# Global context block: 1 MB transfers of one channel half by 2048 columns in place of both halves by 1024

**Profiler page.** One profiled execution on the slowest core, in us unless ns is written; L12 is line 12 of the kernel. 1 busy time (PEld: TensorE's weight loads), 2 busy tenths in 40 slices (PEclk: granted clock), 3 DMA queues, 4 the chain that ended last, 5 costly groups with the idle time before them and its releaser, 6 DMA issues.

```text
span 1470.8 us, 9724 instructions
## 1 busy us (share of the span) xinstructions
PE 1046.5 (71%) x2204; PEld 428.0 (29%) x2204; DVE 939.1 (64%) x1701; ACT 828.2 (56%) x1025; POOL 0.7 (0%) x6
## 2 busy tenths in 40 slices
PE   9897778777777777677677767766766767667650
PEld 4443223232323232232233222222222222223220
DVE  6987777677767766566656665556555556556660
ACT  2386757666666656555455554554554555555552
POOL 0000000000000000000000000000000000000000
PEclk9999999999999989989998998999999899999875
DMA  9889999999999999999999999999999999999989
GB/s 361 331 313 421 421 419 421 420 420 420 421 421 421 421 395 342 323 365 359 362 362 355 347 336 331 339 333 325 343 338 327 337 331 333 337 330 366 365 317 393
DMA packets 140551, 537.65 MB, mean 366 GB/s; under 512 B 8912, under 2 KB 9168, under 8 KB 140496
## 3 DMA queue, kind: packets, MB, share of 16 engines
q1 hardware_dynamic: 139952, 536.91, 98.5%
q10 hardware_dynamic: 544, 0.26, 0.1%
HBM read 268.70 MB, written 268.44 MB: 365 GB/s over the span
## 4 chain that ended last, share of the span: by engine, by line
DMA 87%; DVE 5%; SPq 3%; ACT 1%; issue 1%; PE 1%; ACTq 0%; DVEq 0%
DMA out_dram<-xs 85%; DVE products L308 3%; SPq L141 2%; DVE logits L301 2%; DMA xs<-in_x_dram 2%; ACT xs L262 1%; PE logits L208 1%; PE mapped L219 0%; SPq L152 0%; ACTq L49 0%; ACT weights L256 0%; DVE w2T L295 0%; DVE weighted L321 0%; SPq L164 0%; SPq L162 0%
## 5 line engine op out<-in xcount | busy, mean ns | idle before, releaser
L208 PE MATMUL logits<-xs,neg_w 128*128 128x512 f32 x2048 | 1024.4, 651 | 345.9 <-DMA xs<-in_x_dram 316.3
L208 PEld LDWEIGHTS logits<-xs,neg_w 128*128 128x128 f32 x2048 | 405.0, 206 | 952.1 <-issue 808.9
L301 DVE TENSOR_SCALAR_CACHE_REDUCE logits<-logits,neg_b 128x1024 f32<-128x1024 f32 x256 | 330.8, 1292 | 454.9 <-PE logits L208 454.8
L308 DVE SCALAR_TENSOR_TENSOR products<-xs,exps 128x1024 f32<-128x1024 f32 x512 | 605.0, 1221 | 7.5 <-issue 7.5
L250 ACT ACTIVATE exps<-logits,neg_max 128x1024 f32<-128x1024 f32 x256 | 284.6, 1112 | 511.8 <-DVE logits L301 511.8
L262 ACT ACTIVATE xs<-xs,context 128x1024 f32<-128x1024 f32 x496 | 539.0, 1137 | 38.8 <-DVE context L333 38.8
L250 ACT ACTIVATION_READ_ACCUMULATOR exps<-logits,neg_max 128x1 f32 x256 | 49.3, 193 | 0.0
L308 DVE DVE_READ_ACCUMULATOR products<-xs,exps 128x1 f32 x512 | 42.5, 83 | 0.0
L219 PE MATMUL mapped<-pooled,w2T 128*128 128x1 f32 x128 | 18.7, 268 | 31.9 <-DVE weighted L321 31.9
L256 ACT ACTIVATE weights<-neg_max,neg_top 128x16 f32<-128x16 f32 x16 | 4.9, 308 | 62.3 <-DVE neg_top L316 62.3
L301 DVE DVE_READ_ACCUMULATOR logits<-logits,neg_b 128x1 f32 x256 | 36.4, 142 | 0.0
(11 more groups left out here) (13 smaller groups left out, 4.9 us busy)
## 6 DMA issues: line engine op xcount, KB each, us to landing
out_dram<-xs SPq DMA_DIRECT2D x256, 1024.0 KB, 16.4
xs<-in_x_dram SPq DMA_DIRECT2D x255, 1024.0 KB, 15.3
xs<-in_x_dram SPq DMA_DIRECT2D x2, 512.0 KB, 6.0
xs<-in_L_conv_w_dram ACTq DMA_DIRECT2D x1, 256.0 KB, 3.2
w_cols<-in_L_conv_w_dram SPq DMA_DIRECT2D x1, 1.0 KB, 2.6
neg_b<-in_L_conv_b_dram SPq DMA_DIRECT2D x1, 0.5 KB, 3.3
b_cols<-in_L_conv_b_dram ACTq DMA_DIRECT2D x1, 1.0 KB, 2.9
```

The lines of the kernel that those rows point to most:

```text
L208: last = nc.tensor.matmul(logits[:, buf, part], neg_w1[:, h, :], xs[:, slot(r, k), h, part], start=(h == 0), stop=(h == HALVES - 1))
L301: nc.vector.tensor_scalar(y, y, neg_b1[:, 0:1], None, ALU.add, ALU.min, accum_out=neg_max[:, r, k:k + 1]).then_inc(min_ready, 1)
L308: last = nc.vector.scalar_tensor_tensor(out=products[:, k % EXP_BUFS, h, :], in0=xs[:, slot(r, k), h, :], scalar=1.0, in1=exps[:, k % EXP_ ...
```

**Old kernel.**

- time, median of 3 runs: 1452.42 us (1451.27 to 1459.69)
- the profiled execution: time, span: 1472.6 us, 1470.8 us
- busy, share of the span: TensorE 71%, VectorE 64%, ScalarE 56%, GpSimd 0%
- DMA: 537.65 MB, 140,551 packets, mean 366 GB/s
- chain that ended last: DMA 87%, VectorE 5%, SyncE's queue 3%
- 1 MB store, median from issue to landing: 16.4 us (256 of them)
- 1 MB load, median from issue to landing: 15.3 us (255 of them)

**Reference program.**

```python
n, c, h, w = x.shape
xf = x.reshape(n, c, h * w)
logits = jnp.einsum('ncs,c->ns', xf, w1) + b1
attn = jax.nn.softmax(logits, axis=-1)
pooled = jnp.einsum('ncs,ns->nc', xf, attn)
ctx = jnp.einsum('oc,nc->no', w2, pooled) + b2
return x + ctx[:, :, None, None]
```

**Change tried.** A transfer ("move") now takes 2048 columns of one half of the channels, 128 runs of 8 KB in DRAM, where it took 1024 columns of both halves, 256 runs of 4 KB. The 24 MB of SBUF are 12 slots of two halves by 2048 columns, and a move fills or empties one half of a slot, one of 24 places. A chunk of 1024 columns, in which TensorE, VectorE and ScalarE's exponentials still work, lies in two places; every even chunk waits for two loads, and every odd one for none. The additions of the context take one place, 2048 columns, each. The number of transfers, the order of stores and loads, and their distance of two transfers (`LAG`) stay. The first chunk is still loaded by itself in two parts; the second chunk in two parts of one half each. The core of the diff:

```diff
     CHUNK = 1024
     CHUNKS = H * W // CHUNK
-    SLOTS = 24
+    WIDE = 2 * CHUNK
+    MOVES = HALVES * (H * W // WIDE)
+    SLOTS = 12
+    PLACES = SLOTS * HALVES
...
-        xs = sb("xs", [P, SLOTS, HALVES, CHUNK])
...
-        def slot(r, k):
-
-            return (r * CHUNKS + k) % SLOTS
+        def place(r, t):
+
+            u = (r * MOVES + t) % PLACES
+            return xs[:, u // HALVES, u % HALVES, :]
+
+        def part_of(r, k, h, lo=0, hi=CHUNK):
+
+            at = k % 2 * CHUNK
+            return xs[:, (r * MOVES + k) % PLACES // HALVES, h, at + lo:at + hi]
+
+        def columns(t):
+
+            return slice(t // HALVES * WIDE, (t // HALVES + 1) * WIDE)
...
-            def load(n, r, k, loads_before):
-
-                wait(sp, chunk_loaded[k], loads_before)
-                sp.dma_start(xs[:, slot(r, k)],
-                             x_v[:, bass.ds(n, 1), :, k * CHUNK:(k + 1) * CHUNK]).then_inc(chunk_loaded[k], DONE)
-
-            def stores_and_loads(n, r, first=0, end=CHUNKS):
+            def load(n, r, t, loads_before):
+
+                wait(sp, move_loaded[t], loads_before)
+                sp.dma_start(place(r, t),
+                             x_v[:, bass.ds(n, 1), t % HALVES, columns(t)]).then_inc(move_loaded[t], DONE)
...
-                added = work_out((n + 1) * HALVES)
-                for k in range(CHUNKS):
-                    sp.wait_ge(chunk_added[k], added)
-                    sp.dma_start(out_v[:, bass.ds(n, 1), :, k * CHUNK:(k + 1) * CHUNK],
-                                 xs[:, slot(r, k)]).then_inc(chunk_stored[k], DONE)
-                    if first <= k < end:
-                        m, q = divmod(k - LAG, CHUNKS)
-                        sp.wait_ge(chunk_stored[q], dma_ends[m + 1])
-                        up, q = divmod(k - LAG + SLOTS, CHUNKS)
+                added = work_out(n + 1)
+                for t in range(MOVES):
+                    sp.wait_ge(move_added[t], added)
+                    sp.dma_start(out_v[:, bass.ds(n, 1), t % HALVES, columns(t)],
+                                 place(r, t)).then_inc(move_stored[t], DONE)
+                    if first <= t < end:
+                        m, q = divmod(t - LAG, MOVES)
+                        sp.wait_ge(move_stored[q], dma_ends[m + 1])
+                        up, q = divmod(t - LAG + PLACES, MOVES)
                         load(n + up, (r + up) % ROUND, q, dma_ends[up])
...
             sp.dma_start(xs[:, 0, :, 0:BANK], x_v[:, 0, :, 0:BANK]).then_inc(first_bank_loaded, DONE)
-            sp.dma_start(xs[:, 0, :, BANK:CHUNK], x_v[:, 0, :, BANK:CHUNK]).then_inc(chunk_loaded[0], DONE)
-            for c in range(1, SLOTS):
-                if c == SLOTS - 1:
+            sp.dma_start(xs[:, 0, :, BANK:CHUNK], x_v[:, 0, :, BANK:CHUNK]).then_inc(second_bank_loaded, DONE)
+            for h in range(HALVES):
+                sp.dma_start(xs[:, 0, h, CHUNK:WIDE], x_v[:, 0, h, CHUNK:WIDE]).then_inc(move_loaded[h], DONE)
+            for u in range(HALVES, PLACES):
+                if u == PLACES - HALVES:
                     sp.wait_ge(w2_transposed, HALVES * HALVES)
-                load(c // CHUNKS, c // CHUNKS, c % CHUNKS, c // CHUNKS * DONE)
+                load(u // MOVES, u // MOVES, u % MOVES, u // MOVES * DONE)
...
             def chunk_logits(n, r, k):
-                if k > 0 or not isinstance(n, int):
-                    pe.wait_ge(chunk_loaded[k], DONE * (n + 1))
+                start = k < 2 and isinstance(n, int)
+                if k % 2 == 0 and not start:
+                    for h in range(HALVES):
+                        pe.wait_ge(move_loaded[k + h], DONE * (n + 1))
                 buf = (r * CHUNKS + k) % LOGIT_BUFS
                 wait(pe, exp_ready, CHUNKS * n + k + 1 - LOGIT_BUFS)
                 for b in range(CHUNK // BANK):
-                    if k == 0 and isinstance(n, int):
-                        pe.wait_ge(first_bank_loaded if b == 0 else chunk_loaded[0], DONE)
+                    if k == 0 and start:
+                        pe.wait_ge(first_bank_loaded if b == 0 else second_bank_loaded, DONE)
                     part = slice(b * BANK, (b + 1) * BANK)
                     for h in range(HALVES):
-                        last = nc.tensor.matmul(logits[:, buf, part], neg_w1[:, h, :], xs[:, slot(r, k), h, part],
+                        if k == 1 and start and b == 0:
+                            pe.wait_ge(move_loaded[h], DONE)
+                        last = nc.tensor.matmul(logits[:, buf, part], neg_w1[:, h, :],
+                                                part_of(r, k, h, part.start, part.stop),
                                                 start=(h == 0), stop=(h == HALVES - 1))
...
+            def add_context(n, r, t):
                 act.wait_ge(context_ready, n + 1)
-                for h in range(halves):
-                    nc.scalar.activation(xs[:, slot(r, k), h, :], xs[:, slot(r, k), h, :], ACT.Identity,
-                                         bias=context[:, r, h:h + 1], scale=1.0).then_inc(chunk_added[k], 1)
+                h = t % HALVES
+                nc.scalar.activation(place(r, t), place(r, t), ACT.Identity,
+                                     bias=context[:, r, h:h + 1], scale=1.0).then_inc(move_added[t], 1)
...
-                add_context(LAST, LAST % ROUND, k, halves=HALVES - 1)
+            for t in range(0, MOVES, HALVES):
+                add_context(LAST, LAST % ROUND, t)
...
-            def add_context(n, r, k):
+            def add_context(n, r, t):
 
                 dve.wait_ge(context_ready, n + 1)
-                nc.vector.tensor_scalar(xs[:, slot(r, k), 1, :], xs[:, slot(r, k), 1, :], context[:, r, 1:2], None,
-                                        ALU.add).then_inc(chunk_added[k], 1)
+                nc.vector.tensor_scalar(place(r, t), place(r, t), context[:, r, 1:2], None,
+                                        ALU.add).then_inc(move_added[t], 1)
```

More of the change, by code:

```diff
@@ L40, in context_block_kernel @@
     LAG = 2
-    TOTAL = SAMPLES * CHUNKS
+    TOTAL = SAMPLES * MOVES
     LAST = SAMPLES - 1
-    assert (ROUND * CHUNKS) % SLOTS == 0 and (ROUND * CHUNKS) % LOGIT_BUFS == 0
+    assert MOVES == CHUNKS and (ROUND * MOVES) % PLACES == 0 and (ROUND * CHUNKS) % LOGIT_BUFS == 0
     assert CHUNKS % EXP_BUFS == 0 and LAST % ROUND == 0
@@ L54, in sem @@
             return ctx.enter_context(nc.semaphore(name))
-        xs = sb("xs", [P, SLOTS, HALVES, CHUNK])
+        xs = sb("xs", [P, SLOTS, HALVES, WIDE])
         exps = sb("exps", [P, EXP_BUFS, CHUNK])
@@ L76, in context_block_kernel @@
         w2_rows = xs[:, SLOTS - 1, 0, 0:HALVES * C].rearrange("p (h c) -> p h c", h=HALVES)
-        identity = xs[:, SLOTS - 1, 1, 0:P]
+        identity = xs[:, SLOTS - 1, 0, HALVES * C:HALVES * C + P]
         logits = ctx.enter_context(nc.psum_tensor("logits", [P, LOGIT_BUFS, CHUNK], F32))
@@ L83, in context_block_kernel @@
         first_bank_loaded = sem("first_bank_loaded")
+        second_bank_loaded = sem("second_bank_loaded")
         w1_loaded = sem("w1_loaded")
@@ L94, in context_block_kernel @@
         w2_copied = sem("w2_copied")
-        chunk_loaded = [sem(f"chunk_loaded{k}") for k in range(CHUNKS)]
-        chunk_stored = [sem(f"chunk_stored{k}") for k in range(CHUNKS)]
+        move_loaded = [sem(f"move_loaded{t}") for t in range(MOVES)]
+        move_stored = [sem(f"move_stored{t}") for t in range(MOVES)]
         logits_ready = sem("logits_ready")
@@ L107, in context_block_kernel @@
         context_ready = sem("context_ready")
-        chunk_added = [sem(f"chunk_added{k}") for k in range(CHUNKS)]
+        move_added = [sem(f"move_added{t}") for t in range(MOVES)]
         block = ctx.enter_context(nc.Block())
-        def slot(r, k):
-            return (r * CHUNKS + k) % SLOTS
+        def place(r, t):
[6 more added lines that the diff above has]
+            return slice(t // HALVES * WIDE, (t // HALVES + 1) * WIDE)
         def wait(eng, semaphore, value):
@@ L136, in work_out, with stores_and_loads @@
                 return value
-            def load(n, r, k, loads_before):
-                wait(sp, chunk_loaded[k], loads_before)
-                sp.dma_start(xs[:, slot(r, k)],
-                             x_v[:, bass.ds(n, 1), :, k * CHUNK:(k + 1) * CHUNK]).then_inc(chunk_loaded[k], DONE)
-            def stores_and_loads(n, r, first=0, end=CHUNKS):
+            def load(n, r, t, loads_before):
+                wait(sp, move_loaded[t], loads_before)
+                sp.dma_start(place(r, t),
+                             x_v[:, bass.ds(n, 1), t % HALVES, columns(t)]).then_inc(move_loaded[t], DONE)
+            def stores_and_loads(n, r, first=0, end=MOVES):
                 for m in range(3):
@@ L174, in _ @@
             for n in range(LAST - ROUND + 1, SAMPLES):
-                stores_and_loads(n, n % ROUND, end=min(CHUNKS, TOTAL - SLOTS + LAG - n * CHUNKS))
-            for k in range(CHUNKS):
```

(18 more changed lines are left out.)

**After the run.** The edit saved 3.2% of the run time.

The changed kernel takes 1417.53 us (median of 10 runs, 1403.74 to 1436.08). The kernel before, run beside it, takes 1464.28 us (median of 10, 1451.27 to 1489.29). The ratio is 0.9677, with a 95% interval of 0.9621 to 0.9732: faster by 3.2%. Ratios in this document compare the executions in the faster of a kernel's two states, medians take in all executions, so a ratio can differ a little from the quotient of the medians beside it. The profiled execution of the changed kernel took 1419.67 us, with a span of 1417.6 us; the span before was 1470.8 us.

The account below looks back on a forecast made before the run. The prediction took DMA transfers, not compute, to bound the kernel. From 1452 us it took 50 us off for the late stretch and added 4 us for the later context: 1406 us, given as 1405, range 1295 to 1475.

Parts of the forecast that it names:

- The transfers set the time, not compute.: Whole kernel: the issuing queue waited 1022.1 us for earlier stores to land, only 63.4 us for ScalarE.
- The same runs cost more in the later stretch; the trace doesn't say why.: From 550 to 1420 us the same 4 KB runs move 344 GB/s, against 420 from 130 to 500 us; not compute.
- A partial gain late, if the loss comes from scattered access to memory: 344 to 365 GB/s, 50 us.: Late stretch of 870 us: runs twice as long recover part of the rate, 50 us; full recovery would give 157 us.
- No gain in the early stretch, which looks like the engines' own ceiling.: Early stretch, 130 to 500 us: stays at 420 GB/s, with no gain from the longer runs.
- The context comes later by 3.9 us, paid once, at the end.: Sample ends: a sample's last two chunks arrive together; queued transfers cover most delays between samples, the end costs +4 us.
- all 16 delays exposed (62 us): Strongest way to end slower: no memory gain, 3.9 us exposed at 16 sample ends, 1514 us; slower by over 1%: 0.18.

**Why the prediction was right, and where it was not.**

The forecast was 1405 us, within 1295 to 1475, by a gain in the late stretch (from 550 us on, where the kernel before moves 344 GB/s in place of 420); measured were 1417.53 us against 1464.28 us, a ratio of 0.9677.

**The main cause of the gain** is that 8 KB of DRAM that lie together are moved together, in the stretch in which the transfers run slowly. The changed kernel with 4 KB packets but neighbouring runs kept the gain (0.9663 of before); with its two runs 32 KB apart, and nothing else different, it lost all of it (1.0119), and its rate from 550 to 1300 us fell from 358 to 341 GB/s, that of the kernel before. In the kernel before, the two runs of a partition lie 8 MB apart (128 channels of 64 KB). Whether it is the neighbourhood that helps, or those distances, both powers of two, that harm, no run tells apart.

**"The transfers set the time, not compute."** Right. The queue waited 978.1 us for stores to land, and the engines' work on a chunk stayed the same.

**"The same runs cost more in the later stretch; the trace doesn't say why."** The step was right as far as it went; a condition of the drop could be found. Only two more stores, and their loads, may be issued past the store that is waited for, and one landing of 16 falls behind, to 16 to 18 us where the others need about 10. With one more pair under way (the queue waiting for the store three back in place of two) the kernel before took 1329.85 us in place of 1471.53 us, and the drop was gone. What makes one landing fall behind is open, and so is how that makes packets longer: more instruction fetches (51 in place of 30) did not make the changed kernel slower, and which engine it is, whether it is always the same, and whether the instruction fetches run on it, the trace does not record.

**"A partial gain late, if the loss comes from scattered access to memory: 344 to 365 GB/s, 50 us."** Right in direction and nearly in size: 361 GB/s, 41 us, with what the waiting in pairs costs already taken off. No row stood behind the 365 GB/s, so that the size came near is luck. The condition holds for part of the loss only. All of it is worth 870 x (1 - 344/420) = 157 us; neighbouring runs won 41 us, and a deeper queue, without touching an address, 142 us. So scattered access is what makes the short queue dearer, not what makes the stretch slow: with a queue deep enough the 4 KB runs 8 MB apart moved 420 GB/s in most slices, and 408 from 550 to 1300 us. What in the memory makes neighbouring runs cheaper when the queue is short is open.

**"No gain in the early stretch, which looks like the engines' own ceiling."** Wrong by a little. A packet of 8 KB takes 309 ns, two of 4 KB take 318 ns, and the early rate rose from 420 to 427 GB/s: 6 us. With 4 KB packets in the changed kernel it was 420 again. HBM Reference of the Trainium skill (Specifications (TRN2)) states about 425 GB/s for a core that streams alone, bounded by its 16 DMA engines. The traces agree with 420 to 427 GB/s, and show that the bound moves a little with the packet.

**"The context comes later by 3.9 us, paid once, at the end."** The delay was right: from the last load's landing to the last context it took 1426.2 - 1413.4 = 12.8 us before and 1373.7 - 1357.3 = 16.4 us after, 3.6 us more. These are the rows, of the kernel before and then of the changed one (start, duration in us):

```profile
1399.57 13.85 DMA xs<-in_x_dram
1425.98 0.23 DVE context L333
...
1343.45 13.83 DMA xs<-in_x_dram
1373.43 0.23 DVE context L341
```

That it is paid only once made the term too small. The paired wait alone (TensorE starts an even chunk only when the next chunk's load has landed too), put into the kernel before, cost 1.2%, some 18 us (interval 0.2% to 2.3%), and the changed kernel without neighbouring runs was slower by the same 1.2%. The feared other side, all 16 delays exposed (62 us), is well above that. In the two profiled executions, 12.9 us apart, the kernel with the paired wait loses the same 3.6 us behind the landing of the last load; the other 9.3 us lie ahead of it (the load lands at 1422.7 in place of 1413.4 us), and where they arise is open. So the change is a gain of about 4.5% (from 1.0119 to 0.9663), some 66 us, less about 1.2%, some 18 us, which the waiting in pairs by itself accounts for. The forecast had 50 us less 4 us. Both terms were too small, and that their sum, 46 us, met the measured 47 us is in part luck.

**What to carry to other kernels.**

A DMA busy share of 0.99 says nothing about the rate: compare GB/s between stretches of the same transfers, and if it falls, as here from 420 to 344, look at how many transfers are under way when the issuing queue waits, before looking at addresses. Ask what the wait before each load waits for; one more pair here was worth three times the change of layout (142 us against 47). Where the queue must stay short, let each transfer move neighbouring bytes, and test such a change with the packet's size and the addresses apart.

**What the runs showed of the hardware.**

With two pairs of a store and a load under way, one landing of 16 of a store came to lag: in the kernel before, the last came 14.2 us after the issue and the one ahead of it 13.9 us for stores issued from 130 to 200 us (medians), 14.2 and 11.5 us from 450 to 500 us, and 18.1 and 10.0 us from 900 to 1000 us. The first of the 16 came at 11.3, 7.3 and 7.6 us. Near 530 us the rate dropped; from 550 to 1300 us packets of 159 ns were joined by some 10% that took 466 ns on average. The core's rate fell by 19%, from 420 to 341 GB/s, with 15.8 packets recorded under way on average. With three pairs under way the drop stayed out, in both kernels.

The addresses mattered only there: 4 KB packets moved 420 GB/s early, with parts neighbouring, 32 KB apart or 8 MB apart. DMA: Bandwidth & Descriptors of the Trainium skill (Latency and other measured facts) tells of a loss at row pitches that are large powers of two, in copies between HBM tensors with pitches of 512 KiB and more, with the cause inferred. The pitch between partitions is 64 KB in every kernel here, so no run here shows that effect.
